# Attention in cycles of two steps, with q/k, folds and ones as 64-column halves in one shared PSUM bank

### Which function is being tuned?

```python
# x: (16, 2048, 1024); _layernorm without weights
def attn(x):                                   # called on _layernorm(x)
    qkv = (x @ w_qkv + b_qkv).reshape(Bb, Nn, 3, H, HD).transpose(2, 0, 3, 1, 4)   # H = 16, HD = 64
    q, k, v = (qkv[0], qkv[1], qkv[2])
    q = q + einsum('bhnr,rd->bhnd', einsum('bhnd,dr->bhnr', q, a_q), b_q) * 2.0    # R = 16
    v = v + einsum('bhnr,rd->bhnd', einsum('bhnd,dr->bhnr', v, a_v), b_v) * 2.0
    a = softmax(einsum('bhnd,bhmd->bhnm', q, k) * HD ** (-0.5), axis=-1)
    out = einsum('bhnm,bhmd->bhnd', a, v).transpose(0, 2, 1, 3).reshape(Bb, Nn, Cc)
    return out @ w_proj + b_proj

def ffn(x):                                    # called on _layernorm(x); INNER = 4096
    # _bitlinear: activations rounded to 8 bits by row, weights to -1, 0, 1 times a mean
    gate = silu(_bitlinear(x, w_gate))
    up = _bitlinear(x, w_up)
    return _bitlinear(gate * up, w_down)

x = x + attn(_layernorm(x))
return x + ffn(_layernorm(x))
```

### What does the change do?

Each window is now eight cycles of two steps. A cycle computes both steps' scores (six score banks instead of four), then the values of the two steps before, then one piece of work for bank 7 (`bank7(w, c)`): four pairs of ones matmuls, or four channels of a q/k unit, or a fold, or a projection chunk. The q/k and fold matmuls of this part are issued as two halves of 64 columns each. Ones run in two groups of eight steps per window, so their exps stay in eight slots instead of four; the two denominator halves are transposed one by one and added. Values have one bank and are copied to SBUF before they are scaled. Fold rounds are spread over 28 windows, one each. Of the 20 projection chunks that stood inside attention, 8 stay and 12 come right after it, on four banks; the tile normalisation for the feed-forward is six steps later. The residual rows and fold inputs move to other buffers.

```diff
 TERN_W0, NA = 14, 35
-SUM_AT = [16 * w + t for w in range(14) for t in ((4, 9, 11, 13) if w % 2 == 0 else (4, 9, 12))][:NU]
-TERN_AT = [16 * w + t for w in range(TERN_W0, 29) for t in ((3, 9, 12) if w % 3 == 0 else (9, 12))]
-assert len(SUM_AT) == NU and len(TERN_AT) == NA
+def sums(w):
+    n = lambda v: min(NU, v * 7 // 2 + v % 2)
+    return range(n(w), n(w + 1)) if w < TERN_W0 else range(0)
+def terns(w):
+    n = lambda v: 2 * v + (v + 2) // 3
+    return range(n(w - TERN_W0), min(NA, n(w - TERN_W0 + 1))) if w >= TERN_W0 else range(0)
...
-PJ_FIRST = 29 * 16 + 8
-NPJ = 20
+NPA, NPJ = 8, 20
+PJ_AT = {(29, 5): 0, (29, 6): 1, (30, 1): 2, (30, 2): 3, (30, 5): 4, (30, 6): 5, (31, 1): 6, (31, 2): 7}
...
+FOLD = {}
+for _r in range(28):
+    _w = (_r + 1, 1) if _r < 13 else (_r + 2, 1) if _r < 27 else (28, 2)
+    FOLD[_w] = (*FOLD_ORDER[_r // 2], _r % 2)
...
+    exps = [sb("exps0", [128, 4, 2, 512], BF16, HK), sb("exps1", [128, 4, 2, 512], BF16, J1 + 8192)]
...
+            def values(w):
+                e.wait_ge(*at("pvd", s, w))
+                if w >= 1:
+                    e.wait_ge(*at("onm", s, w - 1))
+                mark(e.tensor_copy(pvs[:], PS[:, 6, :]), "pvc", s, w)
+            def den_lo(w):
+                e.wait_ge(*at("den", s, w, 0))
+                if w >= 1:
+                    e.wait_ge(*at("spr", s, w - 1))
+                mark(e.transpose(dsb[:, 0, :], PS[:, 7, :]), "dlo", s, w)
+            def den_hi(w):
+                e.wait_ge(*at("den", s, w, 1))
+                if w >= 1:
+                    e.wait_ge(*at("onm", s, w - 1))
+                mark(e.transpose(dsb[:, 1, :], PS[:, 7, :]), "dcp", s, w)
             def norm_rec(w):
-                if w >= 0:
-                    x = dsb[:, 0, 0:512:32]
-                    e.wait_ge(*at("dcp", s, w))
-                    mark(e.reciprocal(x, x), "rec", s, w)
-            def norm_spread(w):
-                if w >= 0:
-                    e.wait_ge(*at("rec", s, w))
-                    if w >= 1:
-                        e.wait_ge(*at("onm", s, w - 1))
-                    mark(e.transpose(dsb[:, 1, :].rearrange("p (a b) -> p a b", b=32),
-                                     dsb[:, 0, 0:512:32].unsqueeze(2).broadcast_to([128, 16, 32])), "spr", s, w)
+                x = dsb[:, 0, 0:512:32]
+                e.wait_ge(*at("dlo", s, w))
+                e.wait_ge(*at("dcp", s, w))
+                mark(e.tensor_tensor(x, x, dsb[:, 1, 0:512:32], ALU.add), "dad", s, w)
+                e.wait_ge(*at("dad", s, w))
+                mark(e.reciprocal(x, x), "rec", s, w)
+                e.wait_ge(*at("rec", s, w))
+                mark(e.transpose(dsb[:, 1, :].rearrange("p (a b) -> p a b", b=32),
+                                 x.unsqueeze(2).broadcast_to([128, 16, 32])), "spr", s, w)
             def norm_out(w):
-                if w >= 0:
-                    j, qw = divmod(w, 4)
-                    e.wait_ge(*at("spr", s, w))
-                    mark(e.tensor_tensor(o_fm[:, j, qw * 512:(qw + 1) * 512], PS[:, 4 + w % 2, :],
-                                         dsb[:, 1, :], ALU.mult), "onm", s, w)
+                j, qw = divmod(w, 4)
+                e.wait_ge(*at("spr", s, w))
+                e.wait_ge(*at("pvc", s, w))
+                mark(e.tensor_tensor(o_fm[:, j, qw * 512:(qw + 1) * 512], pvs[:], dsb[:, 1, :], ALU.mult),
+                     "onm", s, w)
...
+            def weights(w, slot):
+                if s > 0:
+                    return
+                for i in list(sums(w))[slot:slot + 1]:
+                    wsum(i)
+                t = list(terns(w))
+                if slot == 0 and len(t) > 0:
+                    wtern(t[0], False)
+                if slot == 1 and len(t) > 0:
+                    wtern(t[0], True)
+                if slot == 2 and len(t) > 1:
+                    wtern(t[1], False)
+                    wtern(t[1], True)
+                if slot == 3 and len(t) > 2:
+                    wtern(t[2], False)
+                    wtern(t[2], True)
...
+                if w > 0:
+                    values(w - 1)
+                    den_hi(w - 1)
+                    if s == 0 and w == TERN_W0:
+                        wmean_sum()
+                    norm_rec(w - 1)
+                    fold_at(w, 1)
+                    norm_out(w - 1)
+                if s == 0 and w == TERN_W0:
+                    wmean()
+                pj_at(w, 1)
+                ln2_at(w, 1)
+                weights(w, 0)
+                fold_at(w, 2)
+                if j + 1 < NP:
+                    qk_evict(j + 1, 2 * qw, 7)
+                pj_at(w, 2)
+                for kt in (3, 5, 7):
+                    ln2_at(w, kt)
+                weights(w, 1)
+                den_lo(w)
+                weights(w, 2)
+                ln2_at(w, 9)
+                pj_at(w, 5)
+                if j + 1 < NP:
+                    qk_evict(j + 1, 2 * qw + 1, 7)
+                ln2_at(w, 11)
+                pj_at(w, 6)
+                weights(w, 3)
+                for kt in (13, 15):
+                    ln2_at(w, kt)
+            values(NWIN - 1)
+            den_hi(NWIN - 1)
             norm_rec(NWIN - 1)
-            norm_spread(NWIN - 1)
             norm_out(NWIN - 1)
+            for x in range(NPA, NPJ):
+                pj_evict(s, e, x // 2, x % 2, 4 + x % 4)
...
+            def halves(bank, cols_, w, x, start, stop):
+                for a in range(2):
+                    m = e.matmul(PS[64 * a:64 * a + 64, bank, cols_], w[:, 64 * a:64 * a + 64], x, start=start, stop=stop)
+                return m
...
+            def qk_half(j, u, c0, c1):
+                t, w = (1, u) if u < 4 else (0, u - 4)
+                for cc in range(c0, c1):
+                    m = halves(7, slice(0, 512), wqk[:, j % 2, t, cc * 128:(cc + 1) * 128],
+                               xn1_fm[:, cc, w * 512:(w + 1) * 512], cc == 0, cc == CC - 1)
+                if c1 == CC:
+                    mark(m, "qkm", s, j, u)
...
+                if kt == 0 and w >= 1:
+                    e.wait_ge(*at("pvc", s, w - 1))
                 for a in range(2):
-                    e.matmul(PS[64 * a:64 * a + 64, 4 + w % 2, :], v_tm[:, kt, j * 128 + a * 64:j * 128 + a * 64 + 64],
-                             exps[:, n % 4, a, :], start=kt == 0, stop=kt == KT - 1)
-                if kt == 0 and w >= 1:
-                    e.wait_ge(*at("dcp", s, w - 1))
-                for a in range(2):
-                    m = e.matmul(PS[64 * a:64 * a + 64, 6, :], oneb[:, 0:64],
-                                 exps[:, n % 4, a, :], start=kt == 0, stop=kt == KT - 1)
+                    m = e.matmul(PS[64 * a:64 * a + 64, 6, :], v_tm[:, kt, j * 128 + a * 64:j * 128 + a * 64 + 64],
+                                 ex_tile(n)[:, a, :], start=kt == 0, stop=kt == KT - 1)
                 if kt == KT - 1:
-                    mark(m, "den", s, w)
+                    mark(m, "pvd", s, w)
+            def ones(w, kts):
+                for kt in kts:
+                    for a in range(2):
+                        m = e.matmul(PS[64 * a:64 * a + 64, 7, :], oneb[:, 0:64], ex_tile(w * KT + kt)[:, a, :],
+                                     start=kt % 8 == 0, stop=kt % 8 == 7)
+                if kt % 8 == 7:
+                    mark(m, "den", s, w, kt // 8)
...
+                if n >= 3:
+                    e.wait_ge(*at("ex", s, n - 3))
                 for a in range(2):
                     hs_ = slice(64 * a, 64 * a + 64)
-                    m = e.matmul(PS[:, 2 * (n % 2) + a, :], qk[hs_, j % 2, 1, kt * 128:(kt + 1) * 128],
+                    m = e.matmul(PS[:, 2 * (n % 3) + a, :], qk[hs_, j % 2, 1, kt * 128:(kt + 1) * 128],
...
+            def bank7(w, c):
                 j, qw = divmod(w, 4)
-                scores(n)
-                if s == 0 and w == TERN_W0 and kt == 0:
-                    e.wait_ge(*at("qke", s, j + 1, 2 * qw - 1))
+                folded = s == 0 and (w, 1) in FOLD
+                if c == 0 and w > 0:
+                    ones(w - 1, range(12, 16))
+                if c in (1, 2) and s == 0 and (w, c) in FOLD:
+                    if c == 1:
+                        e.wait_ge(*at("dcp", s, w - 1))
+                    else:
+                        e.wait_ge(*at("fold", *FOLD[w, 1]))
+                    fold_mm(*FOLD[w, c])
...
+                if c in (1, 2) and j + 1 < NP and not (folded and c == 1):
+                    u = 2 * qw
+                    if u == 0 and (c == 1 or folded):
+                        e.wait_ge(*at(f"wk{(j + 1) % 2}", s, j + 1))
+                        if s > 0:
+                            e.wait_ge(*at(f"wq{(j + 1) % 2}", s, j + 1))
+                        elif j > 0:
+                            e.wait_ge(*at("fold", "q", j + 1, 1))
+                    if folded:
+                        e.wait_ge(*at("fold", *FOLD[w, 1]))
+                    elif w > 0 and c == 1:
```

(144 more changed lines are left out.)

100 lines of the change are left out of this document (41 added, 59 removed).

### Where does the old version spend its time?

How to read it: one execution, slowest core, us unless ns; L and a number is a source line. 1 busy time by engine, 2 the same in 40 slices (tenths; PEclk the granted TensorE clock), 3 DMA queues, 4 the chain that set the end, 5 groups by cost and what they waited for, 6 DMA issues and landing times.

```text
span 2867.6 us, 46337 instructions; the slowest of 8 cores (2859.3 to 2867.6 us)
## 1 busy us (share of the span) xinstructions
PE 2770.1 (97%) x15957; PEld 1143.8 (40%) x15957; DVE 1487.4 (52%) x2431; ACT 1547.3 (54%) x1793; POOL 170.5 (6%) x178
## 2 busy tenths in 40 slices
PE   5999999998999999999999999999999999999998
PEld 2333333333444444444443333333334444444443
DVE  5577766764877637255553222222276572753541
ACT  2388888895544414133323888888853251431330
POOL 0000011113111000000000000000130100000000
PEclk9999999999999999999999999999999999999999
DMA  7487776547563333342550000000262333232233
GB/s 185 131 273 250 246 217 184 180 144 199 176 221 121 118 110 106 116 103 82 182 171 8 8 8 8 9 8 1 67 191 96 113 107 127 89 109 97 97 94 112
DMA packets 97662, 348.85 MB, mean 122 GB/s; under 512 B 10144, under 2 KB 14240, under 8 KB 82848
## 3 DMA queue, kind: packets, MB, share of 16 engines
q1 hardware_dynamic: 74944, 282.44, 31.2%
q0 software_dynamic: 22496, 63.45, 8.1%
HBM read 308.10 MB, written 50.33 MB: 125 GB/s over the span
## 4 chain that ended last, share of the span: by engine, by line
PE 86%; DVE 5%; DMA 4%; issue 3%; ACT 2%; POOL 0%; DVEq 0%; SPq 0%; POOLq 0%; ACTq 0%
PE ps_all L1173 28%; PE ps_all L1296 15%; PE ps_all L1112 10%; PE ps_all L1026 9%; PE ps_all L1090 8%; PE ps_all L1095 7%; PE ps_all L1019 3%; PE ps_all L1270 2%; PE ps_all L1234 2%; DMA s_x<-xr 1%; DMA wv<-w_v 1%; DMA xr<-x 1%; ACT exps L537 1%; DVE wst L764 1%; DVE wtmp L766 1%
## 5 line engine op out<-in xcount | busy, mean ns | idle before, releaser
L537 ACT ACTIVATE exps<-ps_all 128x1024 bf16<-128x1024 f32 x1024 | 1004.4, 1023 | 265.6 <-PE ps_all L1112 260.1
L1173 PE MATMUL ps_all<-gus,xi_fm 128*128 128x512 fp8e4 x4096 | 918.1, 379 | 5.9 <-DVE hbuf L832 5.9
L556 ACT ACTIVATE silu<-ps_all,col 128x512 f32<-128x512 f32 x256 | 176.5, 689 | 759.4 <-PE ps_all L1173 759.1
L1173 PEld LDWEIGHTS ps_all<-gus,xi_fm 128*128 128x128 bf16 x4096 | 391.4, 98 | 446.4 <-issue 10.2
L1296 PE MATMUL ps_all<-ds,hi_fm 128*128 128x512 fp8e4 x2048 | 452.1, 380 | 3.2 <-DVE hi_fm L987 3.2
L1112 PE MATMUL ps_all<-qk 64*128 64x512 bf16 x2048 | 400.0, 387 | 8.8 <-ACT exps L537 5.3
L1090 PE MATMUL ps_all<-exps,v_tm 128*64 128x512 bf16 x2048 | 404.4, 392 | 0.0
L1095 PE MATMUL ps_all<-exps,oneb 128*64 128x512 bf16 x2048 | 392.1, 379 | 0.0
L1026 PE MATMUL ps_all<-xn_fm,wqk 128*128 128x512 bf16 x1024 | 295.5, 384 | 6.0 <-DVE qk L668 6.0
L1296 PEld LDWEIGHTS ps_all<-ds,hi_fm 128*128 128x128 bf16 x2048 | 198.3, 98 | 234.6 <-issue 6.7
L668 DVE TENSOR_SCALAR qk<-ps_all,bqkc 128x512 bf16<-128x512 f32 x128 | 95.8, 749 | 351.6 <-PE ps_all L1026 351.3
(11 more groups left out here) (98 smaller groups left out, 1680.5 us busy)
## 6 DMA issues: line engine op xcount, KB each, us to landing
wst<-w_ffn SPq DMA_DIRECT2D x83, 1024.0 KB, 7.6
gus<-s_g SPq DMA_DIRECT2D x64, 512.0 KB, 3.9
gus<-s_u SPq DMA_DIRECT2D x64, 512.0 KB, 4.9
ds<-s_d SPq DMA_DIRECT2D x128, 256.0 KB, 3.0
xs<-x SPq DMA_DIRECT2D x32, 512.0 KB, 5.6
xr<-x SPq DMA_DIRECT2D x32, 512.0 KB, 5.2
s_x<-xr POOLq DMA_DIRECT2D x32, 512.0 KB, 5.3
rl<-s_x SPq DMA_DIRECT2D x32, 512.0 KB, 4.7
```

Of the source, the lines that this page charges most:

```text
L537: mark(e.activation(exps[:, n % 4, :, :], PS[:, 2 * (n % 2):2 * (n % 2) + 2, :], AF.Exp, scale=ASCALE), "ex", s, n)
L556: mark(e.activation(silu[:, n % 2, :], PS[:, 2 * (n % 2), :], AF.Silu, scale=cl(c_gs + (g % 2) * GT + k)), "si", s, g, n)
L1173: m = e.matmul(PS[:, 2 * (n % 2) + u, :], xi_fm[:, g % 2, cc, k * 128:(k + 1) * 128], gus[:, fw % 2, u, cc * 512:(cc + 1) * 512], start=cc ...
```

### How long did it take before?

| | us of the span | share |
|---|---|---|
| TensorE matmul (PE) | 2770.1 | 97% |
| TensorE weight load (PEld, overlaps PE) | 1143.8 | 40% |
| VectorE (DVE) | 1487.4 | 52% |
| ScalarE (ACT) | 1547.3 | 54% |
| GpSimd (POOL) | 170.5 | 6% |

### What did the forecast say?

The prediction took TensorE, never resting in attention, as the bound, with ScalarE able to follow at about 1.85 us a cycle. Gains of 45 + 17 + 4 = 66 us gave 2801 us, range 2768 to 2824.

### Did it help?

New time over old: 1.0034, so close to no change.

The change makes the kernel slightly slower: 2878.26 us against 2867.38 us, a ratio of 1.0034 with a 95% interval of 1.0019 to 1.0049. Forecast were 2801 us and a range of 2768 to 2824. (The two times are medians over all runs; every ratio, and every time given for an experiment, rests only on runs in which no half of the chip ran at a lowered clock.)

The account below looks back on a forecast made before the run.

Parts of the forecast that it names:

- Step 1: Second sequence, attention: two switches of 0.1 us go per cycle, windows 15.6 to 15.8 us instead of 17.3; gain 45 us.
- Step 2: First sequence, attention: some 2 us of new waits in a window with a fold, windows about 17.3 us; gain 17 us.
- Step 3: At each end, twelve projection chunks leave the exp loop, saving only their switches; 2 us a sequence, 4 us gained.
- The strongest way to slower: First sequence: VectorE, close to full, stretches windows 2.5 us past today's, 70 us over 28, ending at 2885 us; slower 0.03.

### Why was the prediction wrong?

**The cause of the outcome.** Twelve projection chunks per sequence moved from between the exps to behind them, and the first FFN group then ran into a row tile that came back from DRAM too late. VectorE, which works in order, had that tile's statistics ahead of the second gate/up product, and TensorE stood still for 12.2 us in the second sequence. The two gate/up loops became 20.8 us longer, nearly twice the whole 10.9 us lost. With only that one read-back requested earlier, behind the row load of tile 8 rather than of tile 13, the first groups' gate/up loops fell from 127.7 and 125.0 us to 118.0 and 111.7, 23 us in all, and the kernel went from 0.34% slower than before to 0.47% faster. With the 12 chunks moved in the old kernel and nothing else, it became 0.75% slower, 21.5 us, of which 16.6 us lay in the gate/up loops. The late read-back decides the sign of the outcome, but it is not the whole miss: with it cured the kernel takes 2857 us, not 2801. The largest other part is the first sequence, where VectorE's weight operations stood ahead of the evictions that TensorE now waited for.

**Step 1, scores and half-array work in two stretches instead of four: right, but sized too high.** Forecast were cycles of 1.94 to 1.97 us and windows of 15.6 to 15.8 instead of 17.3, 45 us over 28 windows of the second sequence. Measured were windows of 16.2 us and 32.4 us. Half of the cycles do take 1.95 us. In the other four of a window the shared bank passes to another kind of work, and they take 2.07 to 2.10: 0.12 to 0.15 us four times is some 0.5 us a window, 14 us over 28, about the 12.6 us that are missing. I had counted those evictions as hidden behind scores and values. The Trainium skill, TensorEngine Tiling (Array Packing), Key Properties, says that changing the tiling mode, not just the tile, drains TensorE; the trace agrees: in the kernel before, a pair of scores starts 0.31 us after the pair of ones ahead of it, where that pair of ones starts 0.22 us after a pair of values of its own shape.

**Step 2, the first sequence gains 17 us: wrong in sign.** Its windows 0 to 27 lost 9.0 us: 1.8 gained in the first half, where VectorE sums weights, 10.8 lost in the second, where it rounds them. The sum did not follow from its own terms: windows of 18.0 us, less 1.6 for the switches, plus 2 of new waits, give 18.4 and a loss of 11 us, not 17.3 and a gain of 17. That 18.4 is close to the 18.3 measured is luck, since the two halves differ (17.6 and 18.9). I priced the first half's single 2.3 us reduction ahead of the q/k eviction and carried it over to all 28 windows. In the second half a tile costs three operations of 1.22 to 1.26 us each, the second tile's three stand together ahead of the second q/k eviction, and every third window has a third tile at its end, ahead of the next window's value copy: the windows behind such a tile take 19.5 us, the others 18.4, those of the first half 17.6. With most of this work left out (64 of 2048 columns kept) the two halves took 239.4 and 243.9 us instead of 246.7 and 265.3, so it costs 7.3 and 21.4 us. Of the remaining 31 us over the second sequence's windows (18 before the change) some 25 go with the folds, as far as the trace shows: one round makes a short cycle and then a long one, with ScalarE idle for 1.24 us, and 26 windows have one.

**Step 3, moving twelve chunks behind the exp loop gains 4 us: this step failed.** I took the move as neutral for TensorE and priced switches only. From window 28 to the first gate/up matmul the two sequences lost 3.3 and 8.7 us. In the second all of it lies in the last window, which took 27.7 us with two chunks after 28.4 with eight. The layer norm's statistics of the FFN's rows now stood behind value copy and denominators in VectorE's queue, and ScalarE waited for them 5.4 and 2.6 us between two exps; TensorE idled too, and its granted clock was 0.88 from 2070 to 2099 us, where it was 1.00 before. Taking the first of these statistics ahead of the copy made the two stretches 2.8 and 2.6 us shorter. Of the first sequence's 3.3 us, 2.7 are window 28, into which two fold rounds and the last two weight tiles now fall: 18.2 us instead of 15.5, and 15.4 with most of the weight work left out. How the rest divides, no run shows. The larger part, 8.6 and 12.2 us in the gate/up loops, was in no term of the sum. It lay one stage behind the change: the chunks produce the rows that the next group reads back. The Trainium skill, Perfetto Trace Analysis, Tensor Engine Instruction (MATMUL, LD_WEIGHTS), says that ScalarE, VectorE and GpSimd work as a strict FIFO, each instruction in its turn; the trace agrees, with VectorE idle for 12.78 us while a product whose input was there stood behind that wait.

**The strongest way to slower, named beforehand, was another.** It had VectorE overrun by 2.5 us a window in all of the first sequence, 70 us, and ended at 2885 us (by its own terms 2888); that this lies near the 2878 measured is chance. VectorE did slow the rounding half, by 0.8 us a window against before, which alone would still have left the kernel 22 us faster (32.4 gained in the second sequence, less 10.8 here).

**The ledger.** Forecast: 45 + 17 + 4 = 66 us gained. Profiled: 32.4 - 9.0 - 12.0 (window 28 to first gate/up) - 20.8 (gate/up loops) + 1.8 (the rest) = 7.6 us lost in the median core; timed, 10.9 lost in the medians. That cycles and halves pay in the second sequence is borne out; the first sequence's term and the hand-over's had the wrong sign, and the gate/up loops had none. Of the miss, 37 us are the hand-over with those loops, 26 the first sequence and 13 the second.

### What carries over to other kernels?

When work is moved behind a loop, follow what it produces to where it is read again, queue by queue: here a store, a load waiting for its buffer, a read-back behind that load, and an in-order VectorE turned a move that looked neutral into a loss of some 20 us, which one earlier request gave back. A stage that starts earlier is worth only as much as its inputs' requests move with it; put a read-back right behind the store that it needs, not behind loads that wait for later stores. Work that varies from window to window on an evicting engine has to be priced in its worst window, and by what stands ahead of each eviction, since VectorE was busy only 75% of the time where it held TensorE up (149.3 of the 200 us from 400 us on).

### What did the runs show of the hardware?

A pair of 64-column halves that read the same moving data takes the slot of one full-array matmul, 0.22 us: eight halves of q/k at 1809.78 us take 1.05 us from the first start to the last end, which is three slots and the 0.38 us of the last matmul; eight ones matmuls at 1805.72 us, whose halves read different data, take 1.05 us too, and eight full-array matmuls of a chunk at 2127.22 us in the kernel before 1.90 us, seven slots and the last. TensorE paid for the stall twice: in the 20 us from 2130 us its granted clock averaged 0.74 against 1.00 before, a mixture of its two levels. The matmuls after the 12.2 us of idle time were at first 0.43 us apart (weight loads at 2147.11, 2147.54, 2147.97 us) instead of 0.21, until 2148.8 us; the granted clock of 2145.9 to 2148.8 us was 0.50, the lower of the two levels, 1.2 instead of 2.4 GHz.
